# Softmax-weight sums of a two-layer graph kernel: one bf16 product of three parts per edge tile

**Profiler page.** How to read it: one execution, slowest core, us unless ns; L and a number is a source line. 1 busy time by engine, 2 the same in 40 slices (tenths; PEclk the granted TensorE clock), 3 DMA queues, 4 the chain that set the end, 5 groups by cost and what they waited for, 6 DMA issues and landing times. The chain is left out here.

```text
span 3590.7 us, 82254 instructions
## 1 busy us (share of the span) xinstructions
PE 3010.8 (84%) x22670; PEld 2264.2 (63%) x22670; DVE 2564.2 (71%) x8319; ACT 2271.7 (63%) x8782; POOL 2151.1 (60%) x2225
## 2 busy tenths in 40 slices
PE   7399999999999762799955489999898998964998
PEld 5266666666666552699944366666666666633998
DVE  6388787887878774444436388888888888785777
ACT  3276677776777431333413398898888888863665
POOL 3677777777777066566631677777777777362000
PEclk9699899999999755899978699999999999856999
DMA  7655555555554452322238555555555555152222
GB/s 182 137 141 140 135 135 143 135 139 138 135 140 121 138 161 89 93 82 77 82 130 244 150 147 146 142 140 145 139 139 144 140 139 139 49 175 77 68 68 66
DMA packets 534324, 460.39 MB, mean 128 GB/s; under 512 B 315227, under 2 KB 457169, under 8 KB 533899
## 3 DMA queue, kind: packets, MB, share of 16 engines
q0 software_dynamic: 90400, 250.88, 24.9%
q1 hardware_dynamic: 443499, 204.62, 22.9%
HBM read 378.90 MB, written 76.27 MB: 127 GB/s over the span
## 5 line engine op out<-in xcount | busy, mean ns | idle before, releaser
L872 POOL DMA_INDIRECT e1g<-rows,srcE x832 | 835.7, 1004 | 260.1 <-issue 250.6
L1139 DVE TENSOR_TENSOR acc<-acc,ps 128x384 f32 x1664 | 901.7, 542 | 119.9 <-PE ps L1164 79.9
L872 POOL DMA_INDIRECT e0g<-rows,srcE x832 | 809.3, 973 | 260.7 <-issue 248.7
L1151 ACT ACTIVATE e1msg<-e1g,e1wt 128x32 f32<-128x32 f32 x4160 | 903.3, 306 | 49.5 <-PE ps L1164 46.2
L1151 ACT ACTIVATE e0msg<-e0g,e0wd 128x64 f32<-128x64 f32 x2704 | 687.9, 334 | 80.7 <-PE ps L1164 65.4
L1163 PE MATMUL ps<-e1onehot,e1msg 128*128 128x128 f32 x3328 | 593.2, 302 | 74.4 <-DVE e1msg L1113 35.7
L1163 PE MATMUL ps<-e0onehot,e0msg 128*128 128x128 f32 x3328 | 627.7, 314 | 8.5 <-issue 1.9
L1163 PEld LDWEIGHTS ps<-e1onehot,e1msg 128*128 128x128 f32 x3328 | 452.7, 197 | 182.0 <-DVE acc L1139 109.7
L1163 PEld LDWEIGHTS ps<-e0onehot,e0msg 128*128 128x128 f32 x3328 | 467.4, 203 | 119.0 <-issue 65.4
L1164 PE MATMUL ps<-e0onehot,e0wt 128*4 128x128 f32 x1664 | 336.1, 286 | 0.0
L1164 PE MATMUL ps<-e1onehot,e1wt 128*8 128x128 f32 x1664 | 333.6, 283 | 0.0
(11 more groups left out here) (347 smaller groups left out, 4811.1 us busy)
## 6 DMA issues: line engine op xcount, KB each, us to landing
e0relrow<-rel_rows SPq DMA_DIRECT2D x52, 512.0 KB
e1relrow<-rel_rows SPq DMA_DIRECT2D x52, 512.0 KB
ex_xs<-xs SPq DMA_DIRECT2D x56, 257.0 KB
e0g<-rows,srcE POOLq DMA_INDIRECT x832
e0edw<-edst SPq DMA_DIRECT2D x832, 3.0 KB
e1g<-rows,srcE POOLq DMA_INDIRECT x832
e1edw<-edst SPq DMA_DIRECT2D x832, 6.0 KB
t_ya<-yab SPq DMA_DIRECT2D x24, 512.0 KB, 7.7
```

The source lines that it names most:

```text
L872: nc.gpsimd.indirect_dma_start(g[:, u, j, :], None, k.rows, bass.IndirectOffsetOnAxis(ap=row, axis=0),).then_inc(S(f"gathered{u}"), 16)
L1139: nc.vector.tensor_tensor(window, window, aggr[j % NSLOT], ALU.add).then_inc(S("added"), 1)
L1151: last = nc.scalar.activation(msg[:, j % NSLOT, h * DH:(h + 1) * DH], g[:, u, j, h * DH:(h + 1) * DH], ACT.Copy, scale=weight(u, j)[:, h, :])
```

**Starting point.**

| what | before |
|---|---|
| median of 3 runs | 3,598.5 us (3,596.16 to 3,601.96) |
| the profiled execution, its span | 3,592.45 us, 3,590.7 us |
| TensorE (PE) busy | 3,010.8 us, 84% |
| VectorE (DVE) busy | 2,564.2 us, 71% |
| ScalarE (ACT) busy | 2,271.7 us, 63% |
| GpSimd (POOL) busy | 2,151.1 us, 60% |
| mean granted TensorE clock | 0.883 of full speed |
| edge stage 0, last gather ends; last tile added at | 1,170.5 us; 1,210.5 us |

**Computes.**

```python
def _L0_gnn_ref(feat, dist, W, w_att_src, w_att_dst, src, dst):   # the second layer: the same without dist, then elu
    ft = (feat @ W).reshape(n, H, OUT)
    e_src = jnp.sum(ft * w_att_src, axis=-1, keepdims=True)
    e_dst = jnp.sum(ft * w_att_dst, axis=-1, keepdims=True)
    e = e_src[src] + e_dst[dst]
    e = jnp.where(e >= 0, e, NEG_SLOPE * e)
    emax = jax.ops.segment_max(e, dst, num_segments=n)
    ex = jnp.exp(e - emax[dst])
    denom = jax.ops.segment_sum(ex, dst, num_segments=n)
    a = ex / denom[dst] * dist
    m = ft[src] * a
    return jax.ops.segment_sum(m, dst, num_segments=n).reshape(n, H * OUT)

x = x + gnn0(layernorm(x)); x = x + ffn0(layernorm(x))
x = x + gnn1(layernorm(x)); x = x + ffn1(layernorm(x))
```

**Patch.** The weights of a chunk are split by five VectorE operations into three bf16 parts, whose sum is the f32 weight. TensorE multiplies the three parts of all heads side by side (12 or 24 rows) in one bf16 product with the upper halves of the f32 one-hot matrix, whose ones and zeros are whole in them. The three sums stay apart in `acc`. The node stages add them: the transpose of the weights' rows becomes a product with a small 0/1 matrix, `gather`, which is made once at the start. The factor that rescales the first column of a chunk is written for three copies of each head.

```diff
-            12: ["ce_5", "weights"]},
+            12: ["ce_5", "weights", "split_1"], 13: ["split_2", "split_3"], 14: ["split_4"], 15: ["split_5"]},
...
-            11: ["weights"]},
+            11: ["weights", "split_1"], 12: ["split_2"], 13: ["split_3"], 14: ["split_4"], 15: ["split_5"]},
...
+        wt3 = k.sb(t + "wt3", [P, RING, CH, PARTS, H], BF16)
+        wrest = k.sb(t + "wrest", [P, 2, R])
...
-                    nc.scalar.activation(frow[:, D:D + H], ce[:, 1, :], ACT.Exp).then_inc(S("frow"), 1)
+                    nc.scalar.activation(frow[:, D:D + PARTS * H].rearrange("o (k h) -> o k h", k=PARTS),
+                                         ce[:, 1:2, :].to_broadcast([1, PARTS, H]), ACT.Exp).then_inc(S("frow"), 1)
...
+                by_tile = lambda ap: ap.rearrange("p (h j) -> p j h", h=H)
+
+                def split_1():
+                    dve.wait_ge(S("exp"), n + 1)
+                    nc.vector.tensor_copy(wt3[:, u, :, 0, :], by_tile(wt[:, u, :])).then_inc(S("part0"), 1)
+
+                def split_2():
+                    dve.wait_ge(S("part0"), n)
+                    nc.vector.tensor_tensor(by_tile(wrest[:, 0, :]), by_tile(wt[:, u, :]), wt3[:, u, :, 0, :], ALU.subtract).then_inc(S("rest0"), 1)
+
+                def split_3():
+                    dve.wait_ge(S("rest0"), n)
+                    nc.vector.tensor_copy(wt3[:, u, :, 1, :], by_tile(wrest[:, 0, :])).then_inc(S("part1"), 1)
+
+                def split_4():
+                    dve.wait_ge(S("part1"), n)
+                    nc.vector.tensor_tensor(by_tile(wrest[:, 1, :]), by_tile(wrest[:, 0, :]), wt3[:, u, :, 1, :], ALU.subtract).then_inc(S("rest1"), 1)
+
+                def split_5():
+                    dve.wait_ge(S("rest1"), n)
+                    nc.vector.tensor_copy(wt3[:, u, :, 2, :], by_tile(wrest[:, 1, :])).then_inc(S("part2"), 1)
...
-                nc.tensor.matmul(aggr[q][0:H, KD, :], hj(wt[:, u, :])[:, :, j], onehot[:, q, :], start=True, stop=True).then_inc(S("summed"), 1)
+                if j == 0:
+                    pe.wait_ge(S("part2"), c + 1)
+                upper = onehot[:, q, :].bitcast(BF16)[:, 1:2 * P:2]
+                nc.tensor.matmul(aggr[q][0:PARTS * H, KD, :], wt3[:, u, j, :, :].rearrange("p k h -> p (k h)"), upper,
+                                 start=True, stop=True).then_inc(S("summed"), 1)
...
-                    nc.tensor.transpose(psX[m % 4][0:n, D:D + H], k.acc[0:H, KD, row:row + n], k.ident[0:H, 0:H]).then_inc(S("turned_in"), 1)
+                    nc.tensor.matmul(psX[m % 4][0:n, D:D + H], k.acc[0:PARTS * H, KD, row:row + n], k.gather[0:PARTS * H, 0, 0:H], start=True, stop=True).then_inc(S("turned_in"), 1)
```

More of the change, by code:

```diff
@@ L76 @@
 HEADS = (4, 8)
+PARTS = 3
 ACT_TILES = ([0, 2, 3, 4, 5, 6, 7, 8, 9, 10, 11, 12, 15], [1, 2, 4, 5, 7, 9, 10, 11, 12, 15])
@@ L146, in emit @@
         k.eps = k.sb("eps", [P, 1])
+        k.gather = k.sb("gather", [PARTS * HEADS[1], 2, HEADS[1]])
         k.seg = k.dram("seg_start_penalty", [TILES, P])
@@ L358, in rows, with gathers @@
                                                 ALU.subtract, ALU.mult).then_inc(S("normed"), 1)
+                def gathers():
+                    for layer, H in enumerate(HEADS):
+                        rows, into = PARTS * H, k.gather[0:PARTS * H, layer, 0:H]
+                        nc.vector.tensor_tensor(into, k.ident[0:rows, 0:H], k.ident[0:rows, H:2 * H], ALU.add).then_inc(S("gather"), 1)
+                        dve.wait_ge(S("gather"), 2 * layer + 1)
+                        nc.vector.tensor_tensor(into, into, k.ident[0:rows, 2 * H:3 * H], ALU.add).then_inc(S("gather"), 1)
+                    dve.wait_ge(S("gather"), 2 * len(HEADS))
                 def prep_step(ins, number):
@@ L395, in _ @@
                 nc.vector.tensor_copy(wext[:, :, D:W], psA).then_inc(S("wext"), 1)
-                steps = {2: prep_1, 3: prep_2, 4: prep_3, 5: prep_4, 6: prep_5, 7: prep_6}
+                steps = {2: prep_1, 3: prep_2, 4: prep_3, 5: prep_4, 6: prep_5, 7: prep_6, 8: gathers}
                 stats(1)
@@ L1098, in dve_scores @@
                             backward=backward, meet=meet, scan_4=scan_4, sum_0=sum_0, leaky_0=leaky_0, sum_1=sum_1,
-                            leaky_1=leaky_1, diff=diff, weights=weights, ce_1=ce_1, ce_2=ce_2, ce_3=ce_3, ce_4=ce_4, ce_5=ce_5)
+                            leaky_1=leaky_1, diff=diff, weights=weights, split_1=split_1, split_2=split_2, split_3=split_3,
+                            split_4=split_4, split_5=split_5, ce_1=ce_1, ce_2=ce_2, ce_3=ce_3, ce_4=ce_4, ce_5=ce_5)
             BY_ACT = ACT_TILES[layer]
@@ L1678, in turn_in @@
                         nc.tensor.transpose(psX[m % 4][0:n, h * P:(h + 1) * P], k.acc[:, h, m * P:m * P + n], k.ident[:, :])
-                    nc.tensor.transpose(psX[m % 4][0:n, D:D + H], k.acc[0:H, KD, m * P:m * P + n], k.ident[0:H, 0:H]).then_inc(S("turned_in"), 1)
+                    nc.tensor.matmul(psX[m % 4][0:n, D:D + H], k.acc[0:PARTS * H, KD, m * P:m * P + n], k.gather[0:PARTS * H, 1, 0:H], start=True, stop=True).then_inc(S("turned_in"), 1)
                 def turn_back(m):
```

**Predicted.** The gathers were taken to bound both edge stages; 3 to 4 us off the first stage's drain, less in the second, against 1 to 2 us of stretched gathers, gave 3,595 us, range 3,575 to 3,622 us.

**After the run.** The edit cost 7.3% of the run time.

The kernel became slower: 3,859.25 us (median of 4 runs, 3,840.26 to 3,875.81) against 3,597.33 us (3,589.35 to 3,601.96), a ratio of 1.073, 95% interval 1.067 to 1.079. Ratios here leave out a slow run, one more than 1.5% above the fastest of its kernel. The profiled executions have spans of 3,864.0 and 3,590.7 us, 273 us apart. The mean granted clock of TensorE fell from 0.883 to 0.696 of full speed, and TensorE's busy time rose from 3,010.8 to 3,347.8 us although it runs fewer instructions.

What follows compares the result with a forecast made beforehand.

Steps and rivals of the forecast that it cites:

- The gathers bound both edge stages before: Edge stages: GpSimd's 832 gathers set the pace, 1,070 us in the first and 1,096 us in the second; nothing holds them back.
- TensorE is relieved by 0.25 us a tile, and almost none of it lies on the path: TensorE in the edge stages: one 0.15 us pass replaces 0.40 us, saving 4 us a chunk, hidden while gathers run.
- The drain gets 3 to 4 us shorter: After the first stage's last gather, some 40 us: 0.1 us saved for each of about 36 tiles; less in the second.
- Five VectorE operations of about 0.24 us: VectorE, each chunk: five small added operations, about 1.2 us together, placed where it has slack in the first stage.
- 1 to 2 us, in stretched gathers: Gathers beside the added VectorE work: some may run longer, a loss of 1 to 2 us set against the gain.
- The strongest way to a slower kernel: the splits stretch the gathers, 31 us: Gathers: 0.3 us longer a chunk over 104 chunks, kernel about 3,627 us; no own chance, any slower result 0.25.

**Why the prediction was wrong.**

The main cause of the slowdown is TensorE's clock. The change took product work out of each tile, TensorE was then granted 0.60 and 0.69 of full speed in the two edge stages instead of 0.93 and 0.98, and at the lower level it is slower than the gathers that had set the pace: 1.36 us a tile against 1.25 us. Putting unneeded product work back beside the change brought the clock to 0.98 and 0.97 and the time from 3,859 to 3,608 us. Why the clock, once low, stays low while TensorE's records fill every window is not shown.

Point by point:

- *The gathers bound both edge stages before.* Right. Nearly all their idle time before was "issue" (time in which the engine waits for nothing that the profile shows), and in the three kernels in which TensorE had as much product work as before or more, their idle time is again 259 to 261 us a stage and the time is within 0.4% of before.
- *TensorE is relieved by 0.25 us a tile, and almost none of it lies on the path.* This is the step that failed. It took the durations of TensorE's passes as fixed: 0.40 us less 0.15 us. At the upper level the new pass was indeed 0.15 us from start to start, but the old two were 0.32 us (the 0.40 us is a mean of their busy time), so a tile fell from 0.96 to 0.79 us, by 0.17 us. And the four message passes beside it went from 0.71 us to 1.22 us where the clock was at its lower level, which after the change was four fifths of the stretch from 300 to 1,100 us. A tile then took 1.36 us where a gather comes every 1.25 us; the gathers ran into a full ring and waited 131 us for a chunk to be done in the first stage and 91 us in the second. The relief was off the path and the loss was on it.
- *The drain gets 3 to 4 us shorter.* It got 25 us longer in the first stage (65 us after 40) and 22 us in the second. In the first, TensorE's clock was 0.56 where it had been 1.00 (first before, then after):

```profile
1171.00:1211.00 40.00, 38.13 (x272) 1.00 0.02 5
1318.00:1382.00 64.00, 64.00 (x309) 0.56 0.02 3
```

- *Five VectorE operations of about 0.24 us.* Right in the size of one: 1.16 us a chunk. Their cost was allowed 1 to 2 us, in stretched gathers; with the old f32 product kept in place of the bf16 one, they, their wait and the node stages made the kernel 0.33% slower (0.20 to 0.46), about 12 us. In that kernel's profile the first drain is 5 us longer and the gathers of the second stage take 4 us more.
- *The strongest way to a slower kernel: the splits stretch the gathers, 31 us.* It did not come about. A gather took 984 ns instead of 973 in the first stage and 981 instead of 1,004 in the second. The way that came about, the clock, was not among the rivals, though the page of before had a hint that it isn't fixed: in its slices TensorE's clock stands at 0.5 to 0.8 in most places where its busy share drops, and mostly at 0.9 in the edge stages.

```profile
PE   7399999999999762799955489999898998964998
PEclk9699899999999755899978699999999999856999
```

How the 7.3% divide is known in part. The smaller product without the splits made the kernel 5.0% slower in three runs and 3.5% in one on another chip; the splits with the old product 0.3%; the whole 7.3%. The two together cost more than their sum. Without TensorE's wait for the last split the whole change cost 5.9%, so this wait is worth about 1.4% once the clock is low, which is no more than those runs differ, though with the old product it goes along with a cost of 0.3% in all. How much of the remaining 0.9% is VectorE's work stays open. That the amount of product work and not its type counts was seen with two bf16 products of 256 columns in place of one of 128: 3,602 us and a clock of 0.93 and 0.95 in the two stages, in one execution.

More product work went with a higher clock: in the first stage 0.60 after the change, 0.98 with both products. The Trainium skill, in "TensorE: Matmul & The Clock Gate", Part 1, describes the lower clock as the default state, which activity releases; the runs agree in the direction. Full records alone did not bring the upper level: for 112 us after the change TensorE's records fill every window, 4.00 of 4 us, and the clock stays at 0.50. And TensorE's busy time rose from 3,010.8 to 3,347.8 us while it had less product work to do. The Trainium skill's "Trainium Kernel Development and Optimization", section Performance Expectations, calls matmul busy time a bad metric for how close a kernel is to its roofline, the limit set by the chip; this trace agrees.

**What to carry to other kernels.**

An engine that isn't the bottleneck may still have to keep its speed: before taking work from TensorE, price what is left at both clock levels, and ask whether it would still be faster than the bottleneck at the lower one. Here that was 1.36 us a tile at 1.2 GHz against 1.25 us for a gather. This says what a low clock would cost, not whether it will come: the kernel before, at 1.67 us a tile on the lower level, would have been slower still, but it was soon back at the upper one. When a stage slows down after work was removed, read the granted clock by stretches first, and test it by adding unneeded work back, which told the causes apart here.

**What the runs showed of the hardware that was not expected.**

With less product work the clock stayed at 1.2 GHz for 112 us at a time under gapless records, and once for about 320 us, where before it was back at 2.4 GHz after 4 to 16 us (from 300 to 1,100 us). The kernels with the low clock also spread more: four runs of the product without the splits cover 3,768 to 3,827 us and an execution on another chip took 3,721 us, while 14 runs of the kernel before cover 3,588 to 3,600 us. How much of that is the chip was not told apart. And adding an f32 product to every one of 1,664 tiles, 661 us of records, made the changed kernel 251 us faster.
